# An AdaLN block with a spectral filter and a routed FFN on 8 cores: the second norm by halves between the filter's residuals, the next x's norm directly behind, and the block stores and loads issued by GpSimd

## What was changed

The second norm of tiles 2 to 15 is computed half by half: `v_h2half` takes the statistics, a reciprocal root of one column (`v_rsqrt1`), h2 and the moments of h2 of half g directly behind that half's residual, so that half 0 runs ahead of the residual of half 1. The first norm of tile m follows at once; the reciprocal root for the moments of h2 (`v_rstd(v, 2)`) comes behind it. The stores and block loads of z, h2 and the next x's norm are issued by GpSimd, behind the stores of the output and the loads of x; SyncE keeps the loads of W2 and those of the broadcast rows of the second batch entry, which move to other places in its order. The five helpers not shown in full change only the queue's name.

```diff
@@ -217,39 +217,28 @@
         row_store(sp, 1, 4, "row_c", 5, "rows_e")
         row_store(sp, 3, 5, "gate_gb", 1, "rows_e")
         for t in range(NT):
-            if t:
-                z_store(sp, t)
-            for w in range(4):
-                if t == 0:
-                    for l in range(4 * w, 4 * w + 4):
-                        w2_store(sp, l)
-                elif w:
-                    for l in range(4 * w, 4 * w + 4):
-                        w2_load(sp, 16 * t + l)
-                if w == 1 and t:
-                    z_load(sp, t)
-                if w == 2 and 0 < t and t + 1 < NT:
-                    h2_store(sp, t + 1, 0)
-                    h2_load(sp, t + 1, 0)
-                    h2_store(sp, t + 1, 1)
-                    h2_load(sp, t + 1, 1)
-                if w == 2 and t == TPB - 2:
-                    sp.wait_ge(S["rows_d"], 32)
-                    sp.wait_ge(S["rows_e"], 32)
-                    bc_load(sp, 1, 0, "bcga_d")
-                if w == 3 and t == TPB - 2:
-                    bc_load(sp, 1, 1, "bcsb_d")
-                if w == 0 and t == TPB - 1:
-                    bc_load(sp, 1, 2, "bccb_d")
-                if w == 2 and t == TPB:
+            if t == 0:
+                for l in range(16):
+                    w2_store(sp, l)
+            else:
+                n, k = t + 1, 16 * t
+                for l in range(4, 12):
+                    w2_load(sp, k + l)
+                if t == TPB:
                     sp.wait_ge(S["x3_c"], 2 * TPB)
                     bc_load(sp, 1, 3, "bcgb_d")
-                if w == 3 and 0 < t and t + 2 < NT:
-                    h1_store(sp, t + 2)
-                    h1_load(sp, t + 2)
+                for l in range(12, 16):
+                    w2_load(sp, k + l)
             if t + 1 < NT:
                 for l in range(4):
                     w2_load(sp, 16 * (t + 1) + l)
+            if t == TPB - 2:
+                sp.wait_ge(S["rows_d"], 32)
+                sp.wait_ge(S["rows_e"], 32)
+                sp.wait_ge(S["h2_c"], 2 * TPB)
+                bc_load(sp, 1, 0, "bcga_d")
+                bc_load(sp, 1, 1, "bcsb_d")
+                bc_load(sp, 1, 2, "bccb_d")
...
@@ -277,41 +266,40 @@
 
-    def h1_store(sp, t):
-        for g in range(2):
-            sp.wait_ge(S["xn_c"], 2 * t + g + 1)
-            if t > 3:
-                sp.wait_ge(S[f"h1t{g}"], 64 * (t - 3))
-            sp.dma_start(out=xt_h[g], in_=xnb[:, g, :]).then_inc(S[f"xst{g}"], 16)
-
-    def h1_load(sp, t):
-        sp.wait_ge(S["uv_c"], t)
-        for g in range(2):
-            sp.wait_ge(S[f"xst{g}"], 16 * (t - 2))
+    def h1_store(pool, t, g):
+        pool.wait_ge(S["xn_c"], 2 * t + g + 1)
+        if t > 3:
+            pool.wait_ge(S[f"h1t{g}"], 64 * (t - 3))
+        pool.dma_start(out=xt_h[g], in_=xnb[:, g, :]).then_inc(S[f"xst{g}"], 16)
+
+    def h1_load(pool, t):
+        pool.wait_ge(S["uv_c"], t)
+        for g in range(2):
+            pool.wait_ge(S[f"xst{g}"], 16 * (t - 2))
             for b4 in range(4):
-                sp.dma_start(out=h1t[32 * b4:32 * (b4 + 1), 4 * g:4 * (g + 1), :, :].rearrange("p a c j -> p a (c j)"),
...
@@ -362,6 +350,16 @@
             out_store(pool, t - 1)
             if t + 2 < NT:
                 x_load(pool, t + 2)
+            z_store(pool, t)
+            z_load(pool, t)
+            if t + 1 < NT:
+                for g in range(2):
+                    h2_store(pool, t + 1, g)
+                    h2_load(pool, t + 1, g)
+            if t + 2 < NT:
+                h1_store(pool, t + 2, 0)
+                h1_store(pool, t + 2, 1)
+                h1_load(pool, t + 2)
 
     def x_load(pool, t):
         for g in range(2):
@@ -776,10 +774,13 @@
             v_z(v, t)
             if n < NT:
                 v_x2(v, n, 0)
+                v_h2half(v, n, 0)
                 v_x2(v, n, 1)
-                v_h2(v, n)
+                v_h2half(v, n, 1)
+                v_aggr(v, 2)
                 if m < NT:
                     v_norm1(v, m)
+                v_rstd(v, 2)
                 v_clip(v, n, 0)
                 v_clip(v, n, 1)
                 if m < NT:
@@ -828,6 +829,19 @@
             v.scalar_tensor_tensor(out, sq, 1.5, out, ALU.add, ALU.mult)
             v.drain()
 
+    def v_rsqrt1(v, out, var, w, eps):
+        ve, hv, sq = w
+        v.tensor_scalar(ve, var, eps, None, ALU.add)
+        v.drain()
+        v.tensor_scalar(out.bitcast(I32), ve.bitcast(I32), -0.5, MAGIC, ALU.mult, ALU.add)
+        v.tensor_scalar(hv, ve, -0.5, None, ALU.mult)
+        v.drain()
+        for _ in range(3):
+            v.scalar_tensor_tensor(sq, out, out, hv, ALU.mult, ALU.mult)
+            v.drain()
+            v.scalar_tensor_tensor(out, sq, 1.5, out, ALU.add, ALU.mult)
+            v.drain()
+
     def v_moments(v, k, src):
         for g in range(2):
             for h in range(2):
...
@@ -926,10 +946,36 @@
         v_h2stats(v, n)
 
     def v_h2stats(v, n):
-        if n < 2:
-            v_moments(v, 2 + (n == 1), lambda g: h2k[:, g, :])
+        v_moments(v, 2 + (n == 1), lambda g: h2k[:, g, :])
+
+    def v_h2half(v, n, g):
+        x, nat = xs[:, slot(n, g), :], xnb[:, g, :]
+        v.drain()
+        for h in range(2):
+            v.bn_stats(st6[:, g, h, :], x[:, 512 * h:512 * (h + 1)])
+        v.drain()
+        v.bn_aggr(mv[:, 1, g, :], st6[:, g, :, :])
+        v.drain()
+        v_rsqrt1(v, rst[:, 1, g:g + 1], mv[:, 1, g, 1:2], [nw[:, j, 0:1] for j in range(3)], 1e-5)
+        if n == TPB and g == 0:
+            v.wait_ge(S["bccb_d"], 16)
+            v.wait_ge(S["bcsb_d"], 16)
+        if n == 2:
+            v.wait_ge(S["h1_mm"], 6)
         else:
-            v_norms(v, 2)
+            v.wait_ge(S[f"xst{g}"], 16 * (n - 2))
+        v.scalar_tensor_tensor(tmp[:], x, mv[:, 1, g, 0:1], bcg[:, 2, :], ALU.subtract, ALU.mult)
+        v.drain()
+        v.scalar_tensor_tensor(nat, tmp[:], rst[:, 1, g:g + 1], bcg[:, 3, :], ALU.mult, ALU.add)
+        if n == 2:
+            v.wait_ge(S["h2k_mm"], 4)
+        else:
+            v.wait_ge(S["h2t_c"], 2 * n + g - 1)
+        v.drain()
+        v_blocks(v, h2k[:, g, :], nat, 8).then_inc(S["h2_c"], 1)
+        for h in range(2):
+            v.bn_stats(st6[:, g, h, :], nat[:, 512 * h:512 * (h + 1)])
+        v.drain()
 
     def v_h2k(v, n):
         v.drain()
@@ -937,31 +983,13 @@
         if n == 0:
             v.wait_ge(S["bc_c"], 4)
             v.wait_ge(S["bc_c"], 6)
-        if n == TPB:
-            v.wait_ge(S["bccb_d"], 16)
-            v.wait_ge(S["bcsb_d"], 16)
-        for g in range(2):
-            if n == 1:
+        for g in range(2):
+            if n:
                 v.wait_ge(S["h2k_mm"], 2)
-            elif n == 2:
-                v.wait_ge(S["h1_mm"], 6)
-            elif n:
-                v.wait_ge(S[f"xst{g}"], 16 * (n - 2))
-            nat = h2k[:, g, :] if n < 2 else xnb[:, g, :]
             v.scalar_tensor_tensor(tmp[:], xs[:, slot(n, g), :], mv[:, 1, g, 0:1], bcg[:, 2, :], ALU.subtract, ALU.mult)
             v.drain()
-            op = v.scalar_tensor_tensor(nat, tmp[:], rst[:, 1, g:g + 1], bcg[:, 3, :], ALU.mult, ALU.add)
-            if n < 2:
-                op.then_inc(S["h2_c"], 1)
-            else:
-                if n == 2:
-                    v.wait_ge(S["h2k_mm"], 4)
-                else:
-                    v.wait_ge(S["h2t_c"], 2 * n + g - 1)
-                v.drain()
-                v_blocks(v, h2k[:, g, :], nat, 8).then_inc(S["h2_c"], 1)
-                for h in range(2):
-                    v.bn_stats(st6[:, g, h, :], nat[:, 512 * h:512 * (h + 1)])
+            v.scalar_tensor_tensor(h2k[:, g, :], tmp[:], rst[:, 1, g:g + 1], bcg[:, 3, :],
+                                   ALU.mult, ALU.add).then_inc(S["h2_c"], 1)
             v.drain()
 
     def v_clip(v, n, g):
```

More of the change, by code:

```diff
@@ L278, in blocks_in @@
         return AP(scr, g * 128 * width + b4 * run, [[width, 32], [32 * width, 4], [1, run]])
-    def h1_store(sp, t):
-        for g in range(2):
-            sp.wait_ge(S["xn_c"], 2 * t + g + 1)
-            if t > 3:
-                sp.wait_ge(S[f"h1t{g}"], 64 * (t - 3))
-            sp.dma_start(out=xt_h[g], in_=xnb[:, g, :]).then_inc(S[f"xst{g}"], 16)
-    def h1_load(sp, t):
-        sp.wait_ge(S["uv_c"], t)
-        for g in range(2):
-            sp.wait_ge(S[f"xst{g}"], 16 * (t - 2))
-            for b4 in range(4):
-                sp.dma_start(out=h1t[32 * b4:32 * (b4 + 1), 4 * g:4 * (g + 1), :, :].rearrange("p a c j -> p a (c j)"),
-                             in_=blocks_in(xt_h, g, E, b4)).then_inc(S[f"h1t{g}"], 16)
@@ L295, in h2_store @@
[L295 to L305, removed]
-        for g in range(2):
-            sp.wait_ge(S["z_c"], 2 * t + g + 1)
-            sp.dma_start(out=zt_h[g], in_=zk[:, g, :]).then_inc(S[f"zst{g}"], 16)
@@ L310, in z_load @@
-    def z_load(sp, t):
-        for g in range(2):
-            sp.wait_ge(S[f"zst{g}"], 16 * t)
```

(30 more changed lines are left out.)

## The computation

```python
h = layernorm(x) * (1 + ca) + sa                 # ca, sa, ... : six rows from silu(c) @ wmod
x1 = ifft(fft(h) * filt).real                    # circular filter along the 1024 channels
bits = sigmoid(x1 @ W_el + b_el) > 0.5           # 24 bits a token, corrected by a code
x = x + ga * (x1 + corrected(bits) @ W_le + b_le)
h = layernorm(x) * (1 + cb) + sb
r = clip(layernorm(h) @ router_W.T + router_b, -10, 10)
phi, idx = top_k(softplus(r), 8);  Z = phi / (sum(phi) + 1e-6) * tanh(sum(phi))
dyn = sum over the 8 of (h . unit(U[idx])) * Z * unit(V[idx]) * gamma
x = x + gb * (gelu(h @ W1.T) @ W2.T + dyn)       # x: 16 x 2048 x 1024 float32, 4096 hidden
```

## Where the time went without the edit

| | before |
|---|---|
| time, median of 3 runs | 1363.77 us (1356.83 to 1487.35) |
| time of the profiled execution | 1355.1 us |
| its span, slowest core | 1354.0 us |
| mean granted TensorE clock of that core | 0.978 |
| PE busy | 1273.3 us (94%) |
| DVE (VectorE) busy | 892.9 us (66%) |
| ACT (ScalarE) busy | 352.2 us (26%) |
| POOL (GpSimd) busy | 51.2 us (4%), 98 instructions |
| DMA | 254.01 MB, mean 188 GB/s |

### One profiled run, no edit

The page is one execution under the profiler, slowest core; times in us unless marked ns, Lnnn a source line. Parts: engine busy times, 40 slices in busy tenths (PEclk is TensorE's granted clock), DMA queues, the critical chain, the costliest instruction groups (busy, mean ns, idle before and its releaser), DMA issues.

```text
span 1354.0 us, 22685 instructions; the slowest of 8 cores (1343.9 to 1354.0 us)
## 1 busy us (share of the span) xinstructions
PE 1273.3 (94%) x7789; PEld 760.5 (56%) x7789; DVE 892.9 (66%) x1944; ACT 352.2 (26%) x523; POOL 51.2 (4%) x98
## 2 busy tenths in 40 slices
PE   7887978998999999999989999999999999999998
PEld 1222634564657566665647575666666564757574
DVE  3536477677676867677766777677777777677531
ACT  1211241422232222323222322323232322232230
POOL 1011001000000000000000000000000000000000
PEclk9988989999999999999999999999999999999999
DMA  9899999555564555455565646555565555463534
GB/s 290 298 229 201 206 189 214 185 182 179 157 215 158 175 175 182 170 163 197 177 210 171 216 159 192 170 177 186 159 211 168 202 180 179 157 223 120 193 135 155
DMA packets 116546, 254.01 MB, mean 188 GB/s; under 512 B 29155, under 2 KB 61047, under 8 KB 111954
## 3 DMA queue, kind: packets, MB, share of 16 engines
q1 hardware_dynamic: 102128, 198.83, 44.9%
q0 software_dynamic: 13248, 53.16, 16.2%
q10 hardware_dynamic: 1058, 0.58, 0.2%
HBM read 229.12 MB, written 43.33 MB: 201 GB/s over the span
## 4 chain that ended last, share of the span: by engine, by line
PE 40%; DVE 25%; DMA 17%; DVEq 8%; issue 5%; SPq 3%; ACT 1%; POOL 0%; ACTq 0%; POOLq 0%
PE ps L708 18%; PE ps L728 11%; DMA w2r<-W2T 5%; PE ps L588 4%; DVE st L834 4%; DMA xt_scr<-xnb 3%; DMA xs<-wmod 3%; SPq L292 3%; DMA w2bf_scr<-w2r 3%; DVE tmp L951 2%; DMA h1t<-xt_scr 2%; DVE h2k L866 2%; DVEq L961 2%; DVE h1t L876 2%; PE ps L653 2%
## 5 line engine op out<-in xcount | busy, mean ns | idle before, releaser
L728 PE MATMUL ps<-w2r,hid 128*128 128x512 bf16 x2016 | 453.2, 381 | 23.7 <-DMA w2r<-W2T 15.4
L708 PE MATMUL ps<-h2t,w1t 128*128 128x256 bf16 x4096 | 465.6, 275 | 1.3 <-ACT h2t L1286 1.3
L708 PEld LDWEIGHTS ps<-h2t,w1t 128*128 128x128 bf16 x4096 | 404.4, 99 | 59.6 <-issue 2.3
L728 PEld LDWEIGHTS ps<-w2r,hid 128*128 128x128 bf16 x2016 | 197.0, 98 | 261.2 <-issue 37.2
L1419 ACT ACTIVATE hid<-ps 128x512 bf16<-128x512 f32 x256 | 152.9, 597 | 413.8 <-PE ps L708 413.8
L907 DVE TENSOR_TENSOR tmp<-ps,bsb 128x256 f32<-128x256 f32 x32 | 13.6, 425 | 109.2 <-ACT bsb L1395 109.2
L834 DVE BATCH_NORM_STATS2 st<-xs 128x6 f32<-128x512 f32 x128 | 79.1, 680 | 8.6 <-DMA xs<-x 4.4
L876 DVE TENSOR_SCALAR h1t<-h1t,sacol 128x256 bf16<-128x256 bf16 x128 | 34.2, 341 | 70.5 <-DMA h1t<-xt_scr 53.6
L682 PE MATMUL ps<-wgc,h2t 128*128 128x512 bf16 x256 | 61.3, 383 | 2.0 <-ACT h2t L1286 2.0
L685 PE MATMUL ps<-ut,h2t 128*128 128x512 bf16 x256 | 61.3, 383 | 0.0
L1401 ACT ACTIVATE hls<-ps 128x512 f32<-128x512 f32 x32 | 19.1, 597 | 143.1 <-PE ps L685 139.4
(11 more groups left out here) (249 smaller groups left out, 1114.6 us busy)
## 6 DMA issues: line engine op xcount, KB each, us to landing
w2r<-w2bf_scr SPq DMA_DIRECT2D x240, 512.0 KB, 4.8
xs<-x POOLq DMA_DIRECT2D x32, 512.0 KB, 4.9
out<-xs POOLq DMA_DIRECT2D x30, 512.0 KB, 3.0
w2r<-wmod SPq DMA_DIRECT2D x12, 1024.0 KB, 8.9
xs<-wmod SPq DMA_DIRECT2D x12, 1024.0 KB, 10.4
w1t<-W1T POOLq DMA_DIRECT2D x8, 1024.0 KB, 45.2
w2r<-W2T POOLq DMA_DIRECT2D x16, 512.0 KB, 17.9
w2bf_scr<-w2r SPq DMA_DIRECT2D x16, 512.0 KB, 9.8
```

The lines of the kernel that those rows point to most:

```text
L708: mm = pe.matmul(psap[:, 2 + p % 2, T * j:T * (j + 1)], w1t[:, grp, c, o:o + 128], h2t[:, t % 2, c, :], start=(c == 0), stop=(c == 7))
L728: mm = pe.matmul(bout[g][h], hid[:, w % 2, 2 * i + j, 128 * g:128 * (g + 1)], w2r[:, k % 4, j, 512 * h:512 * (h + 1)], start=(w == 0 and i ...
```

## Expected

TensorE sets the pace; nearly all its waits of 22.2 us for uv and 8.2 for W2 go, about 30 us, from about 1360 to 1330 us (range 1312 to 1354). A few us of clock gain stood against new waits of a few us.

## Measured

The kernel now needs 0.57% more time.

The changed kernel took 1373.69 us (median of 20 runs), the kernel before 1363.37 us in the same runs: a ratio of 1.0057, 95% interval 1.0033 to 1.0081. The forecast was 1330 us. The profiled execution has a span of 1365.2 us against 1354.0, on core 5; before it was core 0. The medians also hold executions that were disturbed, which the ratio leaves out.

A forecast was written before the change was run, and what follows sets the result against it.

The forecast's parts named there:

- the next x's norm starts some 5 us earlier: On VectorE, the second norm's first half fills the wait between the residuals, so the next norm starts some 5 us earlier.
- the waits for W2 go: On TensorE, nearly all of the 8.2 us of waiting for blocks of W2 goes, with SyncE almost left to W2's loads.
- GpSimd has room for 30 more issues a tile, at nearly SyncE's pace: GpSimd, 4% busy at about 0.5 us an instruction, much as SyncE took, fits some 30 more issues a tile.
- uv ends 5 to 6 us earlier: VectorE's uv chain ends 5 to 6 us earlier, more than the 2.9 missing; nearly all TensorE's 22.2 us wait goes.
- fewer gaps give some clock back: TensorE's mean granted clock was 0.98; fewer gaps in its work may give a few us back.
- The rival of the prediction: GpSimd's block loads come some 5 us later, uv 2 us later in 13 tiles: about 1390 us; slower by over 2%: 0.08.

## Afterwards

### Why the prediction was wrong

The main cause of the outcome: with the block transfers gone from SyncE's queue, the first four W2 loads of the next tile go out as soon as a buffer is free, and they share the DMA engines with the block loads of the next x. From these blocks VectorE makes uv, for which TensorE waits at the start of every tile. Before, SyncE's in-order queue had kept these four loads behind the blocks. With them held until the blocks had landed, and nothing else moved against the changed kernel, it took 1329.86 us, 2.5% less than the kernel before, where the change by itself took 0.57% more. TensorE's wait for uv fell from 37.3 to 11.9 us, and a block load landed in 2.2 us instead of 4.4. Whether the two streams meet in the DMA engines alone or also in the DRAM behind them, no run separates.

- **That the next x's norm starts some 5 us earlier: right.** On average over 13 tiles its transposes ended 4.4 us earlier, at 39.4 us behind the end of the filter's first half on TensorE instead of 43.75, and VectorE's wait for the filter at its residuals fell from 100.7 to 47.8 us.
- **That the waits for W2 go: right.** The 8.2 us went to nothing, and TensorE was free for the next filter 0.9 us earlier in a tile.
- **That GpSimd has room for 30 more issues a tile, at nearly SyncE's pace: right in the main.** Eight block loads took it 4.46 us to issue in one tile, SyncE 3.80 (4.5 and 3.7 us on average), so 0.8 us of the lost time lies there. With the next x's transfers put on ScalarE's queue instead, and W2 left free, the way from the transposed next x to uv (stores, loads, landing) was 12.05 us, against 12.3 from GpSimd's: another queue does not win the time back.
- **That uv ends 5 to 6 us earlier: the step that failed.** VectorE began it 0.3 us later. The step took the way behind the norm (stores, loads, landing) as fixed, at its length in a trace in which W2's loads stood behind it. That way, counted from the end of the transposes, grew from 7.7 to 12.3 us: 1.9 us more to the first block load, 0.8 us of issue, and 1.9 us more from the last load to uv. The last 1.9 us is what holding W2 took away (4.1 to 2.1 us); the rest stayed. A block load landed in 4.4 us (median) instead of 2.5, and in 2.2 with the next tile's W2 held. That W2 no longer stands behind the block stores was booked as a gain alone; it was also the loss.
- **That fewer gaps give some clock back: the other sign.** Per tile the wait for uv rose by 1.17 us and TensorE's earlier arrival at it saved 0.89; the tile is 1.15 us longer, so 0.87 us lies behind the wait. Most of it is in products that ran slower there: the eight of line 621 (623 before) and the next 32 of W1 took 1.47 and 4.58 us on average after the change, 1.22 and 4.09 before, and 1.10 and 3.72 with W2 held.

The windows of 75 us (busy us and instructions of PE, PEld, DVE, ACT, POOL; granted clock; DMA share; GB/s) show the clock, first before, then after, then with W2 held:

```profile
935.00:1010.00 75.00, 74.11 (x495) 48.03 (x493) 56.11 (x119) 20.83 (x31) 3.20 (x6) 1.00 0.55 182
```

```profile
935.00:1010.00 75.00, 72.63 (x467) 46.17 (x465) 55.11 (x122) 19.81 (x30) 18.59 (x34) 0.98 0.56 176
```

```profile
935.00:1010.00 75.00, 73.71 (x482) 46.92 (x480) 57.74 (x125) 21.05 (x32) 19.65 (x36) 1.00 0.56 180
```

Between 335 and 1235 us the granted clock was below 1.00 in 7 of 12 such windows before, in 11 after, and in one with W2 held. A tile without a wait and at full clock would be about 70.8 us long, an estimate from the run with W2 held (71.72 less its wait of 0.92).

That this run lands on the forecast of 1330 us is partly luck, for the sum behind it is another. Against the kernel before, uv began 1.7 us earlier in a tile, not 5 to 6; TensorE was free for it 0.9 us earlier, waited 0.8 us less, and was 0.4 us faster in what follows: 2.07 us of 73.79 a tile.

The Trainium skill, "DMA: Bandwidth & Descriptors", section "SWDGE vs HWDGE vs iDMA", says that the queues of GpSimd and of SyncE or ScalarE feed different internal queues of the same DMA engines, and that an engine takes turns between them. The traces fit this: the blocks landed in 4.4 us from GpSimd's queue and in 5.0 from ScalarE's with W2 in flight on SyncE's, and in 2.2 without it; the taking of turns itself is not seen in them. The Trainium skill, on the same page under "Specifications", gives GpSimd's path a first byte at about 1 us and that of SyncE or ScalarE about 0.6. No run here shows the first byte; in landing, 2.2 us from GpSimd with W2 held and 2.5 from SyncE before, where some W2 was in flight, no such difference stands out.

The rival of the prediction was that block loads from GpSimd's queue go out or land some 5 us later, so that uv comes 2 us later and the time is 1390 us. The way did grow by 4.6 us, but uv began only 0.3 us later, and of GpSimd's queue as the reason the runs bear out just the 0.8 us of issue. Both parts of the change lose alone: the halves with the old queues took 1.2% more, because the earlier stores then follow four W2 blocks in the same queue and land in 8.0 us instead of 2.7, and TensorE waited 15.7 us for W2 instead of 8.2; the new queues with VectorE's old order took 7.0% more, mainly because the longer way then starts from the late norm and TensorE waits 6.7 us a tile on core 0 (1.7 before), and the granted clock fell (a median of 0.948 over cores 0 to 3, 0.979 before).

What stays open: why the way is still 10.4 us with the next tile's W2 held, where it was 7.7 before. The stores land in 3.9 us instead of 2.7 there, while W2's blocks of the running tile are loaded; whether that is the sharing or GpSimd's queue, no run separates. Loads issued in 4.4 us instead of 3.7 are the other part.

### What to carry to other kernels

An in-order queue also holds back what stands behind a wait, and that can be what keeps the DMA engines free for a transfer on the critical chain; before a bulk stream is given a queue of its own, look at which small transfers then run beside it, and put a wait where the old order had one. When a producer is moved earlier, look up what is in flight at the new time, for the landing time read at the old one need not hold. A chain that ends a few us too late can cost its wait and slower products behind it, as here, so gains and losses there can be larger than the wait alone.

### What the runs showed of the hardware

- A 64 KB block load from DRAM took 2.2, 2.5, 4.4 and 5.0 us (medians) from issue to landing, and a 256 KB store 2.4 to 8.0 us. From one engine, GpSimd, the block load took 4.4 us with the next tile's W2 loads in flight and 2.2 without; from ScalarE, with them, 5.0. The 8.0 us are of stores from SyncE right behind four 512 KB loads in its queue.
- After a wait of 4.08 us that ended at 1077.97 us, the eight first products of the filter (line 621 of the changed kernel) took 1.85 us instead of 1.03 and the next 32 of W1 took 4.55 instead of 3.66. In the window of 1010 to 1085 us TensorE was busy for 70.92 us, that is for all of it but the wait, and the granted clock was 0.98; from 1078 to 1083 us it was 0.66, from 1083 to 1088 us 1.00 again.
- With the new queues and VectorE's old order, core 7 ran whole tiles at a granted clock of 0.81 to 0.83, with TensorE busy all the time, between tiles at 0.99 and 1.00. It was not alone: from 505 to 585 us all four cores of its die read 0.81, from 755 to 835 us cores 6 and 7 did while 4 and 5 read 0.95, and cores 0 to 3 read 0.94 to 0.96 in both:

```profile
590.00:664.00 74.00, 68.53 (x443) 42.99 (x440) 49.78 (x107) 19.32 (x28) 18.65 (x34) 0.99 0.57 178
670.00:750.00 80.00, 80.00 (x439) 46.81 (x438) 50.54 (x109) 19.32 (x28) 18.57 (x34) 0.83 0.52 165
```

In the slowed tiles 32 products of W2 (line 726) took 8.58 us instead of 7.07, and no engine's wait accounts for it. The cause stays open.
